# One attention-and-experts block on one core: routing of the first batch, scatters and shared products moved

### What does this kernel compute?

```
h = layernorm(x) * (1 + ca) + sa
x = x + ga * attention(h)              # 32 query heads, 8 key heads of size 8, causal
h = layernorm(x) * (1 + cb) + sb
x = x + gb * (experts(h) + shared(h))

scores = softmax(h @ gate_w.T)         # 16 experts in 4 groups
the 2 groups with the best expert, among these the 4 best experts, weights normalised
experts(h) = sum over the 4 of weight * down_e(silu(g_e) * u_e)      # inner width 176
shared(h)  = one expert of width 352 for every token
```

### What was edited?

- The first batch's rows are turned and their logits computed in half 6 (`turn_first_rows`, through bank 7, copied by ScalarE in `first_turned`), `begin(0)` and the first exponential follow there, and `choose(0)` comes first in VectorE's last half. The other routing steps of the last half move up.
- GpSimd issues the first four (`AMID`) scatters of batch 0 between the masks of the third and of the last diagonal of the last half.
- The last batch's `shared_down` runs behind the experts, into banks 0 and 1, and VectorE adds it to x directly. Its rows of `y_sum[0]` are cleared in half 1 with one more transfer. `xt` (the experts' rows) moves into `rows`, and SyncE, ScalarE, VectorE and TensorE wait for two products fewer.
- `banks_after` goes: a slot issues whole pairs of banks, at any `g`.

```
+AMID = 4
-        tail = region(O_AT)
-        xt = [tail(ROW) for i in range(XT)]
+        xt = [rows[:, i, :] for i in range(XT)]
+        tail = region(O_AT + REP * T + 3 * T)
...
-        def banks_after(q, slot):
-            n, g = divmod(slot, GH)
-            places = 3 * n + g
-            total = 2 * S_PAIRS[q]
-            if g == 0:
-                return range(0)
-            def upto(k):
-                return (total * k + 3 * (q + 1) - 1) // (3 * (q + 1))
-            return range(upto(places - 1), upto(places))
         def pairs_after(q, slot):
-            return [k // 2 for k in banks_after(q, slot) if k % 2]
+            n = (q + 1) * GH
+            return range(slot * S_PAIRS[q] // n, (slot + 1) * S_PAIRS[q] // n)
...
+                        sp.dma_start(y_sum[0][(B - 1) * T:NT * P, :].rearrange("(t p) d -> p t d", p=P),
+                                     zeros[:, 0:QT, :]).then_inc(s["y_zero"], 16)
...
-                sp.wait_ge(s["sh_down"], 2 * B)
                 def load(t):
...
                             if u + 1 < HALVES:
-                                for k in banks_after(q, slot):
-                                    scores_for_max(u + 1, q, k // 2, k % 2)
+                                for i in pairs_after(q, slot):
+                                    scores_for_max(u + 1, q, i)
...
+                            if u == HALVES - 2:
+                                if (n, g) in ((4, 1), (5, 1)):
+                                    turn_first_rows(n - 4)
+                                if (n, g) == (7, 1):
+                                    logits(0)
                             if u == HALVES - 1:
                                 if (n, g) == (0, 3):
-                                    turn_rows2(0)
-                                if (n, g) == (1, 3):
-                                    logits(0)
-                                if (n, g) == (2, 1):
                                     turn_rows2(1)
+                                if (n, g) == (3, 3):
+                                    positions(0)
                                 if (n, g) == (5, 1):
-                                    positions(0)
-                                if (n, g) == (6, 1):
                                     logits(1)
-                                if (n, g) == (8, 1):
+                                if (n, g) == (7, 1):
                                     turn_rows2(2)
+                def turn_first_rows(c):
+                    pe.wait_ge(s["norm2"], QT)
+                    pe.wait_ge(s["misc_free"], misc_use["rows", c])
+                    for i in range(QT):
+                        last = nc.tensor.transpose(bank[:, MISC, i * P:i * P + P], rows[:, i, c * P:c * P + P], ident[:, :])
+                    last.then_inc(s["misc_ready"], 1)
...
-                for n in range(2, B):
-                    shared_down(n, 0)
-                    shared_down(n, 1)
+                for h in range(2):
+                    shared_down(2, h)
...
                     if p > 0:
                         down(p - 1)
+                for h in range(2):
+                    shared_down(B - 1, h)
...
+                def first_turned(c):
+                    act.wait_ge(s["misc_ready"], misc_use["rows", c] + 1)
+                    nc.scalar.activation(h2T[0][:, c, :], bank[:, MISC, :], ACT.Copy).then_inc(s["misc_free"], 1)
...
-                        if u == HALVES - 1 and q == 1:
+                        if u == HALVES - 1 and q == 2:
                             inverse_deviation(B - 2)
+                            gp.wait_ge(s["numbered"], 4)
+                            gp.wait_ge(s["routed"], 1)
+                            for k in range(AMID):
+                                scatter(0, k)
...
+                            if u == HALVES - 2 and (n, g) == (7, 3):
+                                dve.wait_ge(s["numbered"], 4)
+                                begin(0)
...
                 u = HALVES - 1
-                dve.wait_ge(s["numbered"], 4)
                 take_max(u, QT - 1)
-                turned_rows(0)
-                begin(0)
+                choose(0)
                 for i in range(QT):
                     norm_stats(dve, 2, i)
                 norm_mean(dve, 2)
-                choose(0)
                 turned_rows(1)
                 place(0)
...
+                for h in range(2):
+                    g2 = gate_bc[:, B - 1, 1, :].unsqueeze(1).to_broadcast([P, 2, D])
+                    x_h = X[:, (B - 1) * QT + 2 * h:(B - 1) * QT + 2 * h + 2, :]
+                    dve.wait_ge(ys_out[h], 16 * (B - 1))
+                    dve.wait_ge(s["sh_down"], 2 * B - 1 + h)
+                    nc.vector.tensor_tensor(y_shared[:, h], bank[:, h, :].rearrange("p (t d) -> p t d", t=2), g2,
+                                            ALU.mult).then_inc(s["ys_last"], 1)
+                    dve.wait_ge(s["ys_last"], 2 * h + 1)
+                    nc.vector.tensor_tensor(x_h, x_h, y_shared[:, h], ALU.add).then_inc(s["ys_last"], 1)
```

More of the change, by code:

```diff
@@ L293, in adaln_block @@
                 for q in range(QT - 1):
+                    if u == HALVES - 2 and q == QT - 2:
+                        for c in range(DC):
+                            misc_use["rows", c] = len(misc_use)
                     misc_use["turn", u + 1, q] = len(misc_use)
+            if u == HALVES - 2:
+                misc_use["logits", 0] = len(misc_use)
             if u % 2 == 0 and u > 0:
@@ L297, in adaln_block @@
                     misc_use["project", u // 2 - 1, w] = len(misc_use)
-        for small in (("logits", 0), ("positions", 0), ("logits", 1), ("logits", 2), ("positions", 1), ("positions", 2)):
+        for small in (("positions", 0), ("logits", 1), ("logits", 2), ("positions", 1), ("positions", 2)):
             misc_use[small] = len(misc_use)
@@ L666, in scores_for_max @@
                     buf = first_bank(u, pair)
[L667 to L682, removed]
+                    above(pe, s["s_free"], pair - 1)
+                    for j in range(2):
+                        for c in range(heads):
+                            head = (2 * i + j) * heads + c
+                            at_ = c * n
+                            if q > 0:
+                                nc.tensor.matmul(bank[:, buf + j, at_:at_ + n - P], Q[k][0:PR, head, q * P:q * P + P],
+                                                 K[k][0:PR, head // REP, 0:n - P], start=(c == 0), stop=False,
+                                                 skip_group_check=True)
+                            last = nc.tensor.matmul(bank[:, buf + j, at_ + n - P:at_ + n],
+                                                    Q[k][0:MR, head, q * P:q * P + P],
+                                                    K[k][0:MR, head // REP, q * P:q * P + P],
+                                                    start=(q == 0 and c == 0), stop=(c == heads - 1),
+                                                    skip_group_check=True)
+                    last.then_inc(s["s_ready"], 1)
                 def scores(u, n, g):
@@ L1186, in _ @@
                     shared_silu(3, k)
-                for n in range(2, B):
-                    store(n)
+                store(2)
                 def rows_out_of_psum(t):
@@ L1335, in _, with scatter @@
                 split(0, 2)
+                def scatter(t, k):
+                    gp.indirect_dma_start(x_rows, bass.IndirectOffsetOnAxis(ap=slots[:, t, k:k + 1], axis=0),
+                                          rows[:, t, :], None).then_inc(s["rows_out"], 16)
                 for u in range(HALVES):
@@ L1364, in _ @@
                     for i in range(QT):
[L1365 to L1368 removed]
+                        for k in range(AMID if (m, i) == (0, 0) else 0, TOPK):
+                            scatter(m * QT + i, k)
                 def add_rows(t):
```

56 lines of the change are left out of this document (29 added, 27 removed).

### What did one profiled run look like?

The page is one execution under the profiler, slowest core; times in us unless marked ns, Lnnn a source line. Parts: engine busy times, 40 slices in busy tenths (PEclk is TensorE's granted clock), DMA queues, the critical chain, the costliest instruction groups (busy, mean ns, idle before and its releaser), DMA issues.

```text
span 708.2 us, 11633 instructions
## 1 busy us (share of the span) xinstructions
PE 600.8 (85%) x3377; PEld 325.3 (46%) x3377; DVE 401.7 (57%) x817; ACT 306.2 (43%) x626; POOL 342.7 (48%) x451
## 2 busy tenths in 40 slices
PE   7987999999999999999668459859999999999900
PEld 5554434344433433344224126446666666666500
DVE  5768577777898789877543056302333333333308
ACT  2533577676777577767220033113333333333200
POOL 5017826362735264535747602601666666665640
PEclk8989699999999999999769659979999999999955
DMA  9786579644142414201339902443777777776657
GB/s 266 199 276 132 171 165 339 163 145 103 38 103 47 94 39 103 53 2 35 118 88 364 372 11 98 163 156 96 121 122 134 124 131 125 121 123 117 86 114 281
DMA packets 86195, 98.00 MB, mean 138 GB/s; under 512 B 12884, under 2 KB 78980, under 8 KB 85880
## 3 DMA queue, kind: packets, MB, share of 16 engines
q1 hardware_dynamic: 69512, 75.38, 38.3%
q0 software_dynamic: 14448, 19.80, 16.0%
q10 hardware_dynamic: 2176, 2.10, 0.9%
HBM read 50.55 MB, written 43.65 MB: 133 GB/s over the span
## 4 chain that ended last, share of the span: by engine, by line
PE 55%; DVE 9%; DMA 9%; SPq 7%; another core or an unknown queue 6%; issue 5%; ACT 4%; POOL 3%; DVEq 0%; POOLq 0%; ACTq 0%
PE bank L959 13%; PE bank L707 8%; PE bank L696 7%; PE bank L981 4%; PE bank L673 4%; DVE negm L1438 3%; DMA y_sum<-arena 3%; PE bank L986 3%; PE bank L875 3%; PE bank L947 2%; ACT arena L1126 2%; PE bank L676 2%; POOL arena L1251 2%; DMA q_rows<-arena 2%
## 5 line engine op out<-in xcount | busy, mean ns | idle before, releaser
L1126 ACT ACTIVATE arena<-bank 128x512 f32<-128x512 f32 x320 | 182.9, 600 | 96.4 <-PE bank L696 76.1
L1438 DVE TENSOR_REDUCE negm<-bank 128x2 f32<-128x1024 f32 (+3 forms) x176 | 193.5, 1121 | 52.6 <-PE bank L676 51.4
L1373 POOL DMA_INDIRECT y_sum<-arena x79 | 123.2, 1560 | 102.7 <-DVE arena L1737 58.3
L1251 POOL TENSOR_SCALAR_AFFINE_SELECT arena<-arena 128x512 f32<-128x512 f32 x128 | 81.5, 650 | 123.1 <-ACT arena L1126 120.4
L696 PE MATMUL bank<-arena 75*128 75x512 bf16 x320 | 122.3, 394 | 10.1 <-ACT arena L1126 5.4
L959 PE MATMUL bank<-arena 128*128 x316 | 106.4, 480 | 0.8 <-ACT arena L1193 0.8
L707 PE MATMUL bank<-arena 128*9 128x512 f32 x640 | 86.2, 611 | 13.4 <-ACT arena L1126 11.1
L673 PE MATMUL bank<-arena 72*128 72x128 bf16 (+2 forms) x384 | 89.6, 278 | 8.9 <-DVE negm L1438 7.9
L1367 POOL DMA_INDIRECT x_rows<-arena,slots x64 | 62.2, 972 | 57.4 <-DVE slots L1589 38.6
L676 PE MATMUL bank<-arena 118*128 118x128 bf16 x512 | 87.6, 228 | 2.6 <-DMA arena<-k_rows 2.5
L1737 DVE TENSOR_SCALAR arena<-bank,arena 128x256 f32<-128x256 f32 x79 | 38.2, 484 | 83.5 <-PE bank L989 41.8
(11 more groups left out here) (185 smaller groups left out, 738.1 us busy)
## 6 DMA issues: line engine op xcount, KB each, us to landing
arena<-x_rows SPq DMA_DIRECT2D x79, 144.0 KB, 2.2
arena<-q_rows SPq DMA_DIRECT2D x8, 1200.0 KB, 9.0
q_rows<-arena SPq DMA_DIRECT2D x24, 384.0 KB, 4.3
arena<-up_t SPq DMA_DIRECT2D x2, 2816.0 KB
arena<-y_sum SPq DMA_DIRECT2D x8, 512.0 KB, 6.7
x_rows<-arena SPq DMA_DIRECT2D x17, 144.0 KB
k_rows<-arena SPq DMA_DIRECT2D x24, 96.0 KB, 3.3
arena<-k_rows SPq DMA_DIRECT2D x8, 288.0 KB
```

The costliest lines, as they stand in the source:

```text
L1126: nc.scalar.activation(probs[:, group % SLOTS, g, :], bank[:, score_bank(u, tile), :], ACT.Exp, scale=SCALE).then_inc(s["st_free"], 1)
L1251: nc.gpsimd.affine_select(out=block_, in_=block_, compare_op=ALU.is_ge, fill=0.0, base=0, pattern=[[0, REP], [1, P]], channel_multiplier=- ...
L1373: gp.indirect_dma_start(y_sum[t % 2], bass.IndirectOffsetOnAxis(ap=xt[t % XT][:, D:D + 1].bitcast(U32), axis=0), yo[t % YO], None, compute ...
L1438: nc.vector.tensor_reduce(to, view, AX.X, ALU.max, negate=True).then_inc(s["s_free"], 1)
```

### How long did it take before?

| | us |
|---|---|
| median of three runs | 707.45 |
| lowest, highest | 706.24, 709.49 |
| the profiled execution | 710.14 |
| its span, first to last instruction | 708.2 |

### What happened to the run time?

The edit saved 1.2% of the run time.

| | before | after |
|---|---|---|
| median of all runs | 707.35 (10 runs) | 699.73 (10 runs) |
| lowest, highest | 705.00, 711.04 | 693.92, 704.86 |
| the profiled execution | 710.14 | 700.47 |
| its span | 708.2 | 698.6 |

The ratio is 0.9879, with an interval of 0.9853 to 0.9906: 7.6 us faster, where 5.0 were forecast (702.5 us, range 694.0 to 710.5).

What follows compares the result with a forecast made beforehand. The prediction took the ends of GpSimd's scatter runs to pace the stage from 337 to 472 us. Its terms, -3.7 and -1.3, summed to -5.0 us against the 707.45 median: 702.5 us, range 694 to 710.5.

Steps and rivals of the forecast that it cites:

- The scatters' runs pace this stage: From 337 to 472 us, the ends of GpSimd's scatter runs hold up score tiles, weighing, batch 1's positions and last batch's projection.
- Rival B: Gap at 346.16 us is a late instruction refill, unmoved by fewer scatters; within 1 us of 707; 0.20 shared with D.
- Rival A: After the masks, GpSimd issues 44 scatters without pause, ending at 394.6 instead of 405.03; about 696 us; chance 0.22.
- C: Last half: four scatters between masks open a slow spell, half 7 falls back 7.4 us; 713.8 us; chance 0.16.
- First run 3.7 us sooner, all behind it carried along: Batch 0's scatters end at 354.2 instead of 357.88, and everything that follows shifts as much: -3.7 us.
- what follows is carried along whole: Spell's end, last weighing product, batch 1's slots, 32 scatters, expert weights and last projection all come 3.7 us sooner.
- The sign set for it: Run of twelve ends 3 to 4 us sooner; ScalarE's last tile and the run of 32 shift by as much.
- No spell from four scatters, 0 us: Last half: four scatters between masks end in 5.06 us, within the 4 to 6 us before a spell; cost 0.
- Half 6 grows by 2.90 us: Eight transposes (1.04 us) and sixteen small products (1.86 us) added on TensorE count in full there.
- the test that I had set: The step of the pairs is wrong if half 6 grows by more than its 2.90 us over 36.50.
- Whole pairs, -1.3 us: Attention halves: issuing both banks of a maximum in one slot cuts TensorE's waits; bounds -5.3 to +5.3, a quarter taken.
- Down products, 0 us: Last batch's down products behind the experts end at 684.0 to 689.5, covered by the scatter-adds' drain until 690.27: 0.

Runs made afterwards that it cites:

- the pauses: GpSimd waits after every eighth scatter until all issued have landed: 676.57 us, ratio 0.9579 in the changed kernel; 679.59 us, ratio 0.9619 in the kernel before.
- the padding without scatters: Changed kernel with the last batch's 16 scatters held until the padding stores have landed: 717.98 us in one run; the padding loop took 20.53 us.

### Why was the prediction right, step by step?

**The scatters' runs pace this stage**: right, and shown by taking the cause away (the pauses, the padding without scatters). Rival B, a refill at a fixed place in the program, falls with the same runs; that the scatters in their turn hold up the fetching of instructions is not excluded by any of them. Rival A did not come: the pause between the first run and the run of 32 is 5.14 us. Nor did C: four scatters opened no spell, and eight with masks behind them did not either.

**First run 3.7 us sooner, all behind it carried along**: the run of 32 starts 3.6 us sooner (361.14), made up of other terms. Counted from the first tile of the last half, the sum had the first run end 6.6 us sooner (3.7 and the 2.90 of half 6); it ended 5.6 sooner, since GpSimd got to the scatters at 333.14 instead of 331.3 and to the twelve at 341.07 instead of 339.0. The last half itself began 3.8 us later: half 6 took 4.3 more instead of 2.90, the halves before it gave back 2.3, and the first half had begun 1.8 us later in this execution (72.67 against 70.91, ahead of all that was changed). So the run ended 1.9 us sooner. The other 1.7 came behind it: 5.1 us to the run of 32 instead of 6.8. The mis-sized step is "what follows is carried along whole": it shrank by 1.7. Why is open: that the last three score tiles no longer stand in the spell can't be all of it, for in the three traces where they do, the pause is 4.9 to 5.2 us too. That 3.6 us came out beside 3.7 is luck. The sign set for it, ScalarE's last tile and the run of 32 shifting by as much, did not come: the last tile is taken 14.4 us sooner (345.58 instead of 359.96), the run of twelve ends 1.9 sooner. And the gain that the sum put down to the scatters between the masks is for the greater part that of the early logits: 4.3 of 7.3 us in the table above.

**No spell from four scatters, 0 us**: right. The ten tiles behind them are taken without a gap of more than 1.1 us.

**Half 6 grows by 2.90 us**: it grew by 4.3 (40.79 us from 277.81 to 318.60, before 36.50). By the test that I had set this would make the step of the pairs wrong; but the pairs alone leave this half at 36.49 us. The granted clock was 0.66 from 305 to 315 us. In the kernel with eight scatters between the masks the clock is 1.00 in all of half 6, and it takes 38.13 us: 1.6 us more, less than the 2.90 that I had counted in full. Six of the eleven traces with early logits are like it (37.8 to 38.1 us); in the other five the clock fell and the half took 39.2 to 42.6.

**Whole pairs, -1.3 us**: between the bounds; alone -2.0 in the median, not apart from 0. In the two traces halves 0 to 5 take 205.14 us (72.67 to 277.81) instead of 207.45 (70.91 to 278.36), 2.3 less, but that is one execution each: in the eleven traces with whole pairs they take 205.14 to 210.98, 206.7 in the middle, in the three without 207.22 to 207.98. A gain of about 1 us is what these bear out, and it is not shown beyond their scatter.

**Down products, 0 us**: the cover at the end held. The 24 products took 7.20 us, between the 5.43 of full clock and the 10.9 of half, and VectorE was through at 676.5, 4.2 us ahead of the read-back. In front of the experts the move seems to save up to 1.8 us, which the sum had left out: two stores fewer ahead of the last padding stores' landing.

The four parts, by medians alone or by their absence, give 1.4 + 2.0 + 1.8 + 0.8 = 6.0 of the 7.6 us; none of the four is apart from zero by itself, and whether they help one another by the rest is within the scatter of the runs.

### What carries over to other kernels?

Where several engines stand still at once while one of them only issues transfers, look at the unbroken runs of these transfers before moving the work that waits: here pauses after every eight scatters were worth 23 us in the changed kernel and 27 in the kernel before, the whole rearrangement 7.6. A gain that a trace shows at one point of the chain has to be followed to the end by medians: one execution of the kernel before had a padding loop 5 us longer than six other traces. And a number that was chosen (four scatters between masks) is cheaply tested at zero and at twice as many.

### What was not expected of the hardware?

- An unbroken run of indirect scatters can slow TensorE's signals, ScalarE's starts and SyncE's instructions, but neither VectorE's instructions nor GpSimd's own. Runs of eight (10 us) with pauses of 2.3 us and more did not open a lasting spell, runs of twelve and 32 did. GpSimd need not be idle in the pause, and the pause need not last until all have landed. Pauses of 1.7 to 1.8 us freed SyncE in part.
- Length is not the whole condition. In eight of nine traces with 16 scatters in a row beside the padding loop, these held SyncE alone. In the changed kernel they run from 432.19 to 453.67 us, and 24 products of TensorE take 10.46 us there, with silus 2.84 us apart; in the execution of the kernel before, a silu of the same stretch waits for 9.35 us. What else it takes, and why the engines are held at all, no run here shows.

```profile
438.73 10.46 PE L879 MATMUL bank<-arena 128*128 128x512 f32 x24
445.80 0.60 ACT L1170 ACTIVATE arena<-bank 128x512 f32<-128x512 f32 x1 [2.84 <-PE bank L879]
```

- Inside a spell TensorE goes on in steps: in the changed kernel its single products start at 391.77, 393.87, 395.27, 398.07, 400.17 and 402.97 us, each a multiple of 0.70 us behind the one before.

```profile
395.27 1.01 PE L879 MATMUL bank<-arena 128*128 128x512 f32 x1 [0.39 <-issue]
398.07 1.01 PE L879 MATMUL bank<-arena 128*128 128x512 f32 x1 [1.79 <-issue]
```

- TensorE's clock fell while its records show next to no idle time: busy for 9.97 of 10.00 us at a mean of 0.66, between its two levels of 1.2 and 2.4 GHz, after 27 us at 1.00, and back at 1.00 after it. The Trainium skill ("TensorE: Matmul & The Clock Gate", Part 1) says that activity releases the throttle; here activity did not keep it released, and the measurement decides.
